# Out-degree histogram of a graph kernel with digits of 98 and 64 values in place of 49 and 128

### Which function is being tuned?

```python
ones = jnp.ones((src.shape[0],), feats.dtype)
deg_out = jnp.clip(jax.ops.segment_sum(ones, src, num_segments=n), 1.0)
deg_in = jnp.clip(jax.ops.segment_sum(ones, dst, num_segments=n), 1.0)
h = feats * jax.lax.rsqrt(deg_out)[:, None]
m = jax.ops.segment_sum(h[src], dst, num_segments=n) * jax.lax.rsqrt(deg_in)[:, None]
x = m @ W_gc + b_gc + (feats @ W_res + b_res)
core = _moe_ff(x, Wg, bg, w1, b1, w2, b2)      # logits, top 2, softmax, expert FFNs
y = x + core
# batch norm over nodes, then layernorm(x_in + y)
```

### What does the change do?

The split moves: the low digit has 64 values (`LO`), the high one 98 (`HI`). The 98-wide one-hot becomes the stationary operand and the 64-wide one the moving operand, so the counts come out as 98 x 64. They are copied to two zero-padded halves of 128 columns, and two small fp32 matmuls with constant 0/1 matrices (`halves`) lay them out as the 128 x 49 that the rest of the kernel reads.

```diff
     NFG = (NB - 1) // BPG
+    LO, HI = P // 2, 2 * NB
     BLK7 = 7
...
         EW = NHG * HC
-        OHW = max(OHB * WB * (P + WV), 2 * HC * (P + NB) + EW) // 2
+        OHW = max(OHB * WB * (P + WV), 2 * HC * (LO + HI) + EW) // 2
         with nc.sbuf_tensor("counts_r", [P, AW], F32R) as counts_r:
...
-        HB1, HB2 = HC * P // 2, HC * NB // 2
-        hist_lo = [part(AW + s * HB1, HB1).bitcast(BF16).rearrange("p (c v t) -> p c v t", v=P, t=2) for s in range(2)]
-        hist_hi = [part(AW + 2 * HB1 + s * HB2, HB2).bitcast(BF16).rearrange("p (c v t) -> p c v t", v=NB, t=2) for s in range(2)]
+        HB1, HB2 = HC * LO // 2, HC * HI // 2
+        hist_lo = [part(AW + s * HB1, HB1).bitcast(BF16).rearrange("p (c v t) -> p c v t", v=LO, t=2) for s in range(2)]
+        hist_hi = [part(AW + 2 * HB1 + s * HB2, HB2).bitcast(BF16).rearrange("p (c v t) -> p c v t", v=HI, t=2) for s in range(2)]
         src_i = part(0, EW).bitcast(I32)
...
+        hist_c = sb("hist_c", [HI, 2, P])
+        halves = sb("halves", [HI, 2, NB])
         degs = sb("degs", [P, 2, NB])
...
         bank = [banks[:, i, :] for i in range(8)]
-        hist_ps = bank[0][:, 0:NB]
+        hist_ps, deg_ps = bank[0][0:HI, 0:LO], bank[0][:, P:P + NB]
         prod_ps = [bank[1], bank[2]]
...
-        hist_ready, hist_used, hist_done = sem("hist_ready"), sem("hist_used"), sem("hist_done")
+        hist_ready, hist_used, hist_done, hist_copied, deg_mapped = sem("hist_ready"), sem("hist_used"), sem("hist_done"), sem("hist_copied"), sem("deg_mapped")
         deg_clipped, deg_root, rs_ready = sem("deg_clipped"), sem("deg_root"), sem("rs_ready")
...
                 for c in range(HC):
-                    last = pe.matmul(hist_ps, hist_lo[s][:, c // 2, :, c % 2], hist_hi[s][:, c // 2, :, c % 2], start=False, stop=False, skip_group_check=True)
+                    last = pe.matmul(hist_ps, hist_hi[s][:, c // 2, :, c % 2], hist_lo[s][:, c // 2, :, c % 2], start=False, stop=False, skip_group_check=True)
                 last.then_inc(hist_used, 1)
...
-            pe.matmul(hist_ps, zeros[:, 0:P], zeros[:, 0:NB], start=True, stop=False, skip_group_check=True)
+            pe.matmul(hist_ps, zeros[:, 0:HI], zeros[:, 0:LO], start=True, stop=False, skip_group_check=True)
             with pe.Fori(0, LEAD) as i:
...
             count(NHG - 1, 0)
-            pe.matmul(hist_ps, zeros[:, 0:P], zeros[:, 0:NB], start=False, stop=True, skip_group_check=True).then_inc(hist_done, 1)
+            pe.matmul(hist_ps, zeros[:, 0:HI], zeros[:, 0:LO], start=False, stop=True, skip_group_check=True).then_inc(hist_done, 1)
+            pe.wait_ge(hist_copied, 1)
+            for m in range(2):
+                last = pe.matmul(deg_ps, hist_c[:, m, :], halves[:, m, :], start=(m == 0), stop=(m == 1))
+            last.then_inc(deg_mapped, 1)
...
             digit_g = digit_i.rearrange("p (g c) -> p g c", g=NHG)
-            dve.tensor_scalar(digit_g, src_g, P - 1, None, ALU.bitwise_and)
+            dve.tensor_scalar(digit_g, src_g, LO - 1, None, ALU.bitwise_and)
             dve.wait_ge(binned, 1)
...
             dve.drain().then_inc(sums_copied, 1)
-            dve.tensor_scalar(digit_g, src_g, P.bit_length() - 1, None, ALU.logical_shift_right)
+            dve.tensor_scalar(digit_g, src_g, LO.bit_length() - 1, None, ALU.logical_shift_right)
             dve.drain()
...
             dve.tensor_scalar(tri_eq[:, :], iota[:, 0:P], pcol[:, :], None, ALU.is_ge)
+            for m in range(2):
+                dve.tensor_scalar(halves[:, m, :], iota[0:HI, 0:NB], 2.0, float(m), ALU.mult, ALU.add)
+            dve.memset(hist_c[:, :, :], 0.0)
+            dve.drain()
+            dve.tensor_scalar(halves[:, :, :], halves[:, :, :], pcol[0:HI, :], None, ALU.is_equal)
...
             dve.wait_ge(hist_done, 1)
-            dve.tensor_scalar(degs[:, 0, :], hist_ps, 1.0, None, ALU.max).then_inc(deg_clipped, 1)
+            dve.tensor_copy(hist_c[:, 0, 0:LO], hist_ps)
+            dve.tensor_copy(hist_c[:, 1, LO:P], hist_ps).then_inc(hist_copied, 1)
+            dve.wait_ge(deg_mapped, 1)
+            dve.tensor_scalar(degs[:, 0, :], deg_ps, 1.0, None, ALU.max).then_inc(deg_clipped, 1)
```

### What does the profiler show before the change?

How to read it: one execution, slowest core, us unless ns; L and a number is a source line. 1 busy time by engine, 2 the same in 40 slices (tenths; PEclk the granted TensorE clock), 3 DMA queues, 4 the chain that set the end, 5 groups by cost and what they waited for, 6 DMA issues and landing times.

```text
span 1747.3 us, 43623 instructions
## 1 busy us (share of the span) xinstructions
PE 1499.9 (86%) x11580; PEld 1257.8 (72%) x11581; DVE 1094.7 (63%) x2369; ACT 693.9 (40%) x1579; POOL 513.1 (29%) x449
## 2 busy tenths in 40 slices
PE   5789666999999999999999985889999899999442
PEld 4567554878888888888888864778887787888342
DVE  7779989778787787877778752323333333333585
ACT  1347537444444444444444422333333333333237
POOL 1748610111112121121211123344444444444000
PEclk9899886999999999999999997989999999999666
DMA  8201236000000000000000005776666555655754
GB/s 257 90 24 39 96 129 220 14 26 13 24 12 21 16 12 24 12 24 12 13 24 12 21 13 167 247 243 192 191 214 189 162 181 185 215 173 183 263 186 147
DMA packets 163727, 187.47 MB, mean 107 GB/s; under 512 B 33876, under 2 KB 131959, under 8 KB 163522
## 3 DMA queue, kind: packets, MB, share of 16 engines
q1 hardware_dynamic: 143666, 149.93, 26.9%
q0 software_dynamic: 18144, 35.99, 6.7%
q10 hardware_dynamic: 1872, 1.02, 0.2%
HBM read 140.63 MB, written 51.34 MB: 110 GB/s over the span
## 4 chain that ended last, share of the span: by engine, by line
PE 58%; SPq 10%; issue 9%; DVE 6%; DMA 5%; ACT 4%; POOL 4%; DVEq 2%; ACTq 0%; another core or an unknown queue 0%; POOLq 0%
PE banks L1012 32%; PE banks L1000 9%; PE banks L1131 6%; PE banks L1122 6%; SPq L500 2%; POOL work L561 2%; POOL work L566 2%; DMA ytab<-work,lt 2%; DVE work L1227 2%; SPq L492 2%; PE banks L1031 1%; PE banks L1104 1%; ACT big L858 1%; ACT work L648 1%; DMA work<-xtab,lt 1%
## 5 line engine op out<-in xcount | busy, mean ns | idle before, releaser
L1012 PE MATMUL banks<-parts_r,counts_r 128*128 128x512 f32 x2401 | 605.7, 401 | 1.8 <-issue 1.0
L1012 PEld LDWEIGHTS banks<-parts_r,counts_r 128*128 128x128 f32 x2401 | 437.8, 189 | 90.7 <-issue 4.9
L752 ACT CAST counts_r<-banks 128x784 fp32r<-128x784 f32 x392 | 300.6, 817 | 431.2 <-PE banks L1000 412.8
L1227 DVE TENSOR_TENSOR work<-edge,iota_two 128x1024 bf16<-128x1024 bf16 (+1 forms) x784 | 433.9, 622 | 51.6 <-PE banks L1000 41.9
L595 POOL DMA_INDIRECT lists<-entry,slot x98 | 122.0, 1245 | 634.1 <-DVEq L1468 585.9
L1131 PE MATMUL banks<-big,work 128*128 x992 | 245.2, 390 | 17.5 <-ACT work L819 16.3
L1122 PE MATMUL banks<-work 128*128 128x128 f32 x1984 | 252.9, 282 | 2.4 <-issue 0.9
L1122 PEld LDWEIGHTS banks<-work 128*128 128x128 f32 x1984 | 239.0, 197 | 9.5 <-issue 9.1
L1131 PEld LDWEIGHTS banks<-big,work 128*128 128x128 f32 x992 | 179.0, 190 | 53.8 <-issue 30.5
L1000 PEld LDWEIGHTS banks<-work 128*128 128x128 bf16 x3136 | 152.5, 98 | 72.9 <-issue 68.4
L1000 PE MATMUL banks<-work 128*128 128x98 bf16 x3136 | 184.7, 210 | 18.3 <-DVE work L1227 9.2
(11 more groups left out here) (206 smaller groups left out, 1148.9 us busy)
## 6 DMA issues: line engine op xcount, KB each, us to landing
work<-in_L_gnn_w_dram SPq DMA_DIRECT2D x64, 512.0 KB
big<-in_L_gnn_w_dram SPq DMA_DIRECT2D x64, 512.0 KB
ytab<-zeros SPq DMA_DIRECT2D x1, 12416.0 KB
big<-in_L_gnn_b_dram SPq DMA_DIRECT2D x64, 128.0 KB
restab<-big SPq DMA_DIRECT2D x7, 896.0 KB, 4.1
big<-xtab SPq DMA_DIRECT2D x7, 896.0 KB
res_mem<-restab SPq DMA_DIRECT2D x24, 256.0 KB, 2.7
xtab<-pair_mem SPq DMA_DIRECT2D x24, 256.0 KB, 2.2
```

The lines of the kernel that those rows point to most:

```text
L752: nc.scalar.copy(counts[h][:, :, i * WB * WN:(i + 1) * WB * WN].rearrange("p b (h w) -> p h b w", h=2), built_ps[i % 2][:, :, 0:WB * WV // ...
L1012: last = pe.matmul(agg_ps[h], counts[h][:, b, :], parts[:, b, :], start=(b == 0), stop=(b == NB - 1))
L1227: return dve.tensor_tensor(hot, digits.rearrange("p (c t) -> p c t", t=2).unsqueeze(2).to_broadcast([P, c, n, 2]), iota_two[:, 0:n, :].uns ...
```

### How fast was the old version?

| what | value |
|---|---|
| median of 3 runs | 1779.83 us (1768.36 to 1781.76) |
| profiled execution, its span | 1749.16 us, 1747.3 us |
| busy over the span: PE, DVE, ACT, POOL | 86%, 63%, 40%, 29% |
| histogram one-hots on DVE, first to last start | 19.4 to 256.8 us |
| median of the 101 one-hots of 2048 elements; two of them in a row start at | 1218 ns; 183.80 and 185.41 us |
| 140 to 170 us: PE, DVE busy of 30.00; granted clock | 27.27, 28.86; 1.00 |
| 80 to 140 us: PE, DVE busy of 60.00 | 50.18, 44.17 |
| 187 to 204 us: PE, DVE busy of 17.00 | 1.80, 17.00 (one one-hot took 17.23 us) |
| 30 to 262 us: waits of histogram loads (PEld) for DVE, of DVE for PE | 40.5 us, 26.9 us |
| 30 to 262 us: ACT copies (line 665) waiting for PE's line 920 | 50.5 us |

### Did it help?

The kernel now needs 2.8% more time.

The changed kernel takes 1824.68 us (median of 10 runs, 1815.86 to 1837.57), the kernel before 1777.86 us (10 runs, 1766.20 to 1791.40). The ratio is 1.0278 with a 95% interval of 1.0237 to 1.0319: 47 us slower. The profiled executions were 1818.23 us (span 1816.4 us) and 1749.16 us. The second is some 29 us quicker than its own median, so the two traces lie further apart (69 us) than the two kernels do. Ratios leave out executions more than 1.5% above the fastest of the same kernel, and so they can differ from the quotient of two medians.

What follows compares the result with a forecast made beforehand. TensorE and VectorE were taken to pace the step together. Longer TensorE steps (28 us), less absorbed idle time (10 us) and 3 us on VectorE, plus a 2 to 3 us tail, were summed to about +20 us: 1800 us, range 1775 to 1830.

Steps and rivals of the forecast that it cites:

- 98-wide loads are slower than 128-wide ones: Histogram matmuls on TensorE: loading 98 columns at one a clock was estimated at 50 ns a matmul in place of 27.
- The step: TensorE's step of two 16-matmul groups while features are multiplied: 0.7 us more, over some 40 steps, 28 us.
- TensorE's idle time in the search stage: TensorE's idle time between 80 and 140 us, 10 us, was to absorb part of the longer steps.
- VectorE's saving: One-hots on VectorE: 1.65 us a group in place of 1.78, 13 us over 101 groups if VectorE alone set the pace.
- The tail: Ahead of the scales: building the constants, two copies, two matmuls and their waits add 2 to 3 us on the path.

### Why was the prediction wrong?

The prediction said 1800 us, some 20 us slower, because the histogram's matmuls now load 98 columns and TensorE sets the step. The direction was right, the size less than half of the 47 us measured. Its terms add up to 17 to 18 us.

- **That 98-wide loads are slower than 128-wide ones: right.** It estimated 50 ns a matmul in place of 27; the trace gives 47. With 98-wide loads alone in the kernel before it was 46 ns, with zero columns added to make them 128 wide in the changed kernel it was 31 ns (0.49 us for 16). The Trainium skill, "TensorE: Matmul & The Clock Gate", section "Weight-path perf modes — Fast Weight Load (FWL) and DoubleRow", says that the fast load is on when the number of weights is 128 and the input is not FP32. The trace agrees: 27 and 31 ns a matmul with 128 columns, 46 and 47 ns with 98.
- **The step: too large.** It said 0.7 us more a step over 40 steps, 28 us. Measured: 3.22 to 3.56 us, 0.34 us more over 49 steps, 17 us. A group did grow as forecast (0.44 to 0.75 us, twice a step), but TensorE had not been full before: the second group of a step started 0.53 us after the two transposes and now starts 0.25 us after them, so that 0.28 us of the longer loads filled a gap that had stood there.
- **That TensorE's idle time in the search stage (where sorted edge ends are looked up) would absorb 10 us: wrong, and this is the step that failed.** It took idle time of an engine as room, and the sum has no term for what GpSimd's indirect gathers do to TensorE. There the idle time grew. The feature matmuls done during the three series of 25 gathers fell from 76, 65 and 103 to 40, 34 and 4, and the time lost in them rose from 22 to 65 us in the two traces; in the first two series, from 21 to 36 us.
- **VectorE's saving: right as a duration, wrong as a gain.** The one-hots take 0.69 + 0.97 us of a group undisturbed, where 1.22 + 0.56 us was, as forecast. But a VectorE with less to do is part of the loss: with the low one-hot built 128 wide again and nothing else changed, the first two series had 83 and 73 feature matmuls in place of 40 and 34. With 128-wide loads and short one-hots the step fell to 3.03 us and the kernel took 1804.31 us; with the low one-hot 96 wide besides, so that VectorE paces the step at 3.50 us, it took 1782.44 us.
- **The tail: right and small.** From the histogram's last matmuls to the clipped degrees it is 1.75 us and not 0.44; the constants take 0.8 us.

The main cause, then: VectorE's shorter one-hots hold GpSimd's indirect gathers up less, so that in the first two series the gathers come every 1.25 us (median) and not every 1.61, and during dense gathers TensorE's matmuls come one by one, mostly 1.4 to 2.8 us apart. VectorE then finds no free buffer and falls idle, and beside an idle VectorE the gathers stay dense. The slow 98-wide loads come on top, with 0.34 us in each of 49 steps, 17 us.

What shows it, by the feature matmuls done in the first two series of gathers (76 and 65 before, 40 and 34 in the changed kernel):

- With VectorE's work alone put up again in the changed kernel (low one-hot 128 wide, loads still slow) they were 83 and 73, and the gathers came 1.9 us apart.
- With 98-wide loads alone in the kernel before they were 81 and 74, although TensorE paced the step at 3.52 us. With 128-wide loads alone in the changed kernel they were 28 and 17, although the step was 3.03 us. So the stalls in these series follow VectorE's one-hots and not the loads.
- With nothing but the last 25 gathers spaced out, to 3.7 us, TensorE did 56 feature matmuls in 31.7 us where it had done 4, and the ratio fell from 1.0278 (1.0237 to 1.0319) to 1.0171 (1.0118 to 1.0223).
- With both undone (128-wide loads, low one-hot 96 wide) but a step of 3.50 us, almost the 3.56 us of the changed kernel, they were 80 and 73, and the time is that of the kernel before (ratio 1.0015, interval 0.9991 to 1.0039).

What stays open: how the 47 us divide. Longer steps give 17 us, the first two series 15 us, the constants and the tail 2 us; the other 13 us have no account. The last series adds 29 us between the two traces, but whether it does between the medians is not shown: stalls appear in it in every trace where its gathers were not spaced out, that of the variant which equals the kernel before included (8 feature matmuls), except in that of the kernel before, which is 29 us quicker than its median. Loads of 98 columns alone gave about 1791 us (after an allowance of 31 us for seven more expert tiles, an estimate) beside 1773 us; short one-hots with wide loads 1804 us beside the same. This suggests some 20 and 30 us, but the second ratio's interval reaches from 0.9895 to 1.055. Filling VectorE's time to just the length of TensorE's mended only the second series (1808.98 us, ratio 1.0216). What the gathers and TensorE's instruction stream share was not found. It is not the volume of the transfers: the stretch with 4 feature matmuls moved 52 GB/s, one of the kernel before with 76 moved 81 GB/s. And over 60 to 210 us the trace shows only two packets of instruction loads.

### What carries over to other kernels?

Try a bf16 stationary operand filled up to 128 columns before a narrower one: here a matmul with zero columns added took 31 ns and one with 98 columns 47 ns. Where two engines pace a loop together, relieving one cannot shorten the step by much, and it can cost: look at what a third engine does faster once one has less to do. Price a step by the gaps as well as by the busy time, and look for idle time that no wait explains ("issue") beside other engines' DMA work before taking idle time as room. When an execution with a trace is 29 us quicker than the median, as here, count what it alone shows with care.

### What did the runs show that was not expected?

- TensorE can be held up with all its operands ready while GpSimd issues indirect gathers 1.25 us apart: matmuls came singly, mostly 1.4 to 2.8 us apart, and the granted clock fell to 0.50, the lower level, in the stretch from 160.4 to 191.7 us. With gathers 3.7 us apart the clock was at 1.00 and steps were whole.
- A gather of GpSimd lasts 0.94 us while VectorE is idle and mostly 1.31 us beside the one-hots of the kernel before (1.12 to 1.98 us).
- GpSimd's adds of 4.0 us hold a one-hot of VectorE for as long: in the kernel before one took 17.23 us beside four adds that ran 15.70 us without a pause, in the changed kernel 4.50 us beside one add. The Trainium skill, "SBUF — State Buffer", section "SBUF: two separate sides", describes the port pair that the two engines share as "an exclusive lock, not a bandwidth split", also for a VectorE operation with two SBUF inputs against a GpSimd operation that reads SBUF; the trace agrees in that the one-hot ended only behind the last add, though it is recorded as begun 0.43 us ahead of the first.
- More work on VectorE, with results that nobody reads, need not make a kernel slower: with 128-wide loads it took 1804.31 us (4 runs, 1779.70 to 1815.82) with the low one-hot 64 wide and 1782.44 us (10 runs, 1775.55 to 1785.45) with it 96 wide. The four runs spread too far for the times alone to show a gain; in the traces the histogram's last matmuls start at 321.66 and 295.26 us.
